# Expert layers in steps of 256 rows, with the weights as stationary operand

## The chip, the core and the metric

One core of one Trainium2 chip runs the whole program. Its engines each work through a queue of their own and wait for each other through semaphores: TensorE (PE; its weight loads are shown as PEld), VectorE (DVE), ScalarE (ACT), GpSimd (POOL), and SyncE (SP), which here only issues DMAs. The metric is the device time of one execution in microseconds (us).

## What is computed

The reference embeds 16 images (49 patches each) and 16 texts (128 tokens each), runs a test-time-training attention over each pair's 177 tokens, and then a mixture of experts: 2832 tokens, 8 experts, the best 2 of them per token. Only the expert layer matters here. In the reference's words, cut to the core:

```
tokens = layernorm(h) * gamma + beta               # width 192
gates  = top-2 softmax weights, 0 elsewhere        # [T, 8]
h = silu(einsum('td,edf->etf', tokens, w1))        # w1: 8 x 192 x 768
y = einsum('etf,efd->etd', h, w2)                  # w2: 8 x 768 x 192
out = residual + einsum('te,etd->td', gates, y)
```

The kernel computes only the two chosen experts of each token.

## The kernel before, in words

The program has four stages, one after the other, each an own block of instruction streams: the front (patch and text embedding), the attention (`attention_stage`), the routing (`route_stage`) and the experts (`expert_stage`).

**Routing.** Every token gets two places in a list that is sorted by expert. The list is cut into slots of P = 128 rows; each expert's part is padded to whole slots, which makes SLOTS = 52. TensorE forms, from one-hot tables that VectorE, GpSimd and ScalarE write in eight rounds (`rows_of`, `slots_of` L1262 and L1267, `gates_of`, `fill` L1534), for each slot the rows to be read (`slot_row`) and the gates (`slot_gate`); `slot_expert` names the slot's expert. The normalised tokens go to a table in DRAM (193 wide; the last column is the token's own row number), the residuals to the output.

**Experts.** One step handles one slot. The buffers alternate between two halves, u = s % 2. In the order of the data:

- GpSimd gathers 128 rows of the table by an indirect DMA (`gather`, L1583), three steps ahead.
- TensorE turns them (`turn_x`, L1705 and L1706), two transposes, as the width 192 is 128 + 64.
- ScalarE takes the result out of PSUM and applies the norm's scale and shift (`take_x`, L1618 and L1619).
- VectorE splits x (`split_x`, L1649 to L1656) into an upper part, rounded to the type f32r, and a lower part, the rest. The 64 leftover rows hold both parts one above the other.
- TensorE computes the hidden layer (`up`, L1718). x is the stationary operand, the weights stream: two halves of 384 columns, each the sum of five products (upper x by upper and lower weights, lower x by upper weights, and the two of the leftover rows).
- ScalarE applies Silu to all 768 columns (`hidden`, L1626).
- TensorE turns the result, six transposes of 128 x 128 (`turn_h`, L1728), VectorE copies it out (`take_hT`, L1662).
- TensorE computes the output (`down`, L1737): six products in full f32, each of which shows as two records of 192 columns.
- VectorE multiplies by the gate (`result`, L1673), GpSimd adds the rows to the output by an indirect DMA (`add_rows`, L1592), after the adding DMA before it has landed.

The streams' order is written by hand. TensorE's step s is turn_h(s), up(s+1), turn_x(s+2), down(s); VectorE's is take_hT(s), the output's row numbers (`result_meta`), split_x(s+2), result(s); ScalarE's is hidden(s+1), take_x(s+2); GpSimd's is gather(s+3), add_rows(s). The middle steps run in a loop of two.

**Weights.** w1 is split into upper and lower parts before the experts start: during the attention stage SP loads it in 16 pieces (`load_up`), and GpSimd splits each with two casts and two subtractions (`split_up`, L737 to L747), into the four tensors `upA_hi`, `upA_lo`, `upB_hi`, `upB_lo`. w2 (`down_w`) is loaded by SP at the end of the routing (L1231).

**Attention.** Eight steps, in which VectorE has long chains of products (L884 to L957; L916 is one, L933 comes once per step).

Of the kernel before, what the change touches and what calls it, by code (L numbers as in the profile page):

```python
# [15 lines left out]
B, SEQ, DM, PATCHES = 16, 128, 192, 49  # L16
P = 128
PAIRS = B // 2
TILES = 3 * PAIRS
LO = DM - P  # L20
# [10 lines left out]
SLOTS = (2 * B * TOKENS + EXP * (P - 1)) // P  # L31
MAXT = (B * TOKENS + P - 1) // P
# [9 lines left out]
def early_fusion(nc: bass.Bass, win, w5, gb5, tok_b, ids, ids_next, link, wte, txt_gb, wprojT, wvalT, woutT,  # L42
# [29 lines left out]
    with whole:  # L72
# [12 lines left out]
        def front_stage(ctx):  # L85
# [5 lines left out]
            def spare(rows, *shape):  # L91
                nonlocal at
                n = 1
                for d in shape:
                    n *= d
                view = room[0:rows, at:at + n].bitcast(f32)
# [552 lines left out]
        def attention_stage(ctx):  # L649
# [26 lines left out]
            PART = FF // 2  # L676
            up, up_in, split, turn = sb("up", [P, 2, 2, PART]), [sem("up_in0"), sem("up_in1")], sem("split"), sem("turn")
# [19 lines left out]
            def _(sp):  # L697
# [4 lines left out]
                def load_up(n, u):  # L702

                    if late(n, 2):
                        sp.wait_ge(split, n * 4 - 4)
                    f = ds(n * PART, PART)
                    sp.dma_start(up[:, u, 0], fw1[0:P, f]).then_inc(up_in[u], 16)

                    sp.dma_start(up[0:LO, u, 1], fw1[P:DM, f]).then_inc(up_in[u], 16)
                    sp.dma_start(up[LO:P, u, 1], fw1[P:DM, f]).then_inc(up_in[u], 16)  # L710
                pairwise(sp, EXP * FF // PART, load_up)
# [3 lines left out]
            def _(pool):  # L715
# [16 lines left out]

                def split_up(n, u):
                    c = ds(n * PART, PART)
                    pool.wait_ge(up_in[u], (n // 2) * 48 + 48 if isinstance(n, int) else n * 24 + 48 - 24 * u)
                    pool.sem_inc(turn, 1)
                    nc.gpsimd.tensor_copy(upA_hi[:, c], up[:, u, 0]).then_inc(split, 1)  # L737

                    pool.wait_ge(split, n * 4 + 1)
                    pool.sem_inc(turn, 1)  # L740
                    nc.gpsimd.tensor_copy(upB_hi[:, c], up[:, u, 1]).then_inc(split, 1)
                    pool.wait_ge(split, n * 4 + 2)
                    pool.sem_inc(turn, 1)
                    nc.gpsimd.tensor_tensor(upA_lo[:, c], up[:, u, 0], upA_hi[:, c].bitcast(f32), SUB).then_inc(split, 1)
                    pool.wait_ge(split, n * 4 + 3)
                    pool.sem_inc(turn, 1)
                    nc.gpsimd.tensor_tensor(upB_lo[:, c], up[:, u, 1], upB_hi[:, c].bitcast(f32), SUB).then_inc(split, 1)  # L747
                    pool.wait_ge(split, n * 4 + 4)
                    pool.sem_inc(turn, 1)
                pairwise(pool, EXP * FF // PART, split_up)  # L750
# [410 lines left out]
        def route_stage(ctx):  # L1161
# [20 lines left out]
            iota_e, iota_s, iota_k = sb("iota_e", [P, EXP]), sb("iota_s", [P, SLOTS]), sb("iota_k", [P, MAXT])  # L1182
# [7 lines left out]
            of_row, of_slot = sb("of_row", [P, BUF, 2, 3, P]), sb("of_slot", [P, BUF, 2, 3, 2, SLOTS])  # L1190
            in_slot = sb("in_slot", [P, BUF, 2, 3, SLOTS])
# [25 lines left out]
            def _(sp):  # L1217
# [13 lines left out]
                sp.dma_start(down_w[:], fw2.rearrange("p (e c d) -> p e c d", e=EXP, c=FC)).then_inc(experts_in, 16)  # L1231
# [5 lines left out]
            def _(pool):  # L1237
# [4 lines left out]
                for n, (dst, pattern, start, down) in enumerate((  # L1242
                        (back_e, [[-1, EXP]], EXP, 0), (iota_e, [[1, EXP]], 0, 0), (iota_s, [[1, SLOTS]], 0, 0), (iota_k, [[P, MAXT]], 0, 0),
# [660 lines left out]
```

## Time and profile before

| | |
|---|---|
| median of 3 runs | 677.76 us (677.23 to 678.54) |
| profiled execution, its own time | 675.91 us |
| its span, first to last instruction | 674.1 us, 12274 instructions |
| busy, share of the span | PE 91%, PEld 74%, DVE 60%, ACT 34%, POOL 37% |
| TensorE's mean granted clock, share of full speed | 0.972 |
| HBM | 28.07 MB read, 9.76 MB written |

Busy time of TensorE counts a multiply from its start to its modelled end; as multiplies are pipelined, two records overlap. The pace of a group is therefore read from starts: the distance of two starts over the number of instructions between them. A mean duration of 0.331 us with starts 0.171 us apart is usual here. "xN" on a line of the timeline says that N instructions are merged into it, and the time is from the first one's start to the last one's end. A name such as `all_room` is the memory in which the split weights lie.

### The profile page before, as it was taken

To read this page: it belongs to the slowest core of one execution; us is meant where nothing else is said; L and a number is where in the kernel's file an instruction comes from. 1 tells how busy PE (TensorE), PEld (TensorE's weight loads), DVE (VectorE), ACT (ScalarE), POOL (GpSimd) and SP (SyncE) were. 2 spreads that over 40 slices of the span, in tenths; PEclk is the share of its full clock that TensorE was granted. 3 is DMA by queue.
4 is the path that set the end of the run, shared out by engine and by line. 5 is a ranking of instruction groups with operands and counts; after the bars stand their busy time and mean duration, and the time that the engine had idled before them with its cause. 6 is when DMAs were issued, how large, how long until landed. Compare 5 with 4: busy or idle time off the path is not lost. (4 is left out here: it accounts for less than half of the span.)

```text
span 674.1 us, 12274 instructions
## 1 busy us (share of the span) xinstructions
PE 610.9 (91%) x3368; PEld 496.3 (74%) x3369; DVE 407.1 (60%) x1126; ACT 226.2 (34%) x496; POOL 251.7 (37%) x261
## 2 busy tenths in 40 slices
PE   6799899999899999998797679999999999999993
PEld 2355577976687887865484559988889989989883
DVE  3486768570879888885567924554554554554551
ACT  1224332033545454540381523223323322323320
POOL 6511342016777300000100723545545545545542
PEclk9999999998999999999896889999999999999998
DMA  6996000003222000000167001222222222222210
GB/s 152 220 234 175 24 1 1 1 21 104 77 88 71 23 1 0 0 1 0 49 218 286 1 24 22 37 41 35 41 41 35 35 39 35 41 41 35 40 23 0
DMA packets 28650, 39.00 MB, mean 58 GB/s; under 512 B 6443, under 2 KB 24703, under 8 KB 28495
## 3 DMA queue, kind: packets, MB, share of 16 engines
q1 hardware_dynamic: 17310, 26.04, 13.6%
q0 software_dynamic: 10752, 11.08, 10.2%
q10 hardware_dynamic: 560, 1.55, 0.9%
q8 instruction: 14, 0.23, 0.2%
q14 instruction: 14, 0.11, 0.1%
HBM read 28.07 MB, written 9.76 MB: 56 GB/s over the span
## 5 line engine op out<-in xcount | busy, mean ns | idle before, releaser
L1592 POOL DMA_INDIRECT out_h<-exp_ys,exp_into x52 | 82.8, 1592 | 119.5 <-DVE exp_ys L1673 115.0
L1737 PE MATMUL ps<-down_w,exp_hT 128*128 x624 | 113.3, 331 | 1.6 <-DVE exp_hT L1662 1.1
L1737 PEld LDWEIGHTS ps<-down_w,exp_hT 128*128 128x128 f32 x624 | 100.0, 190 | 6.5 <-issue 4.0
L1626 ACT ACTIVATE exp_hs<-ps 128x768 f32<-128x768 f32 x52 | 42.2, 811 | 181.6 <-PE ps L1718 181.6
L1649 DVE COPY exp_meta<-exp_xs 128x1 f32<-128x1 f32 x52 | 8.0, 154 | 122.7 <-ACT exp_xg L1619 122.7
L1718 PE MATMUL ps<-all_room,exp_xA_hi 128*128 x208 | 58.5, 362 | 7.2 <-DVE exp_xB L1656 5.1
L1583 POOL DMA_INDIRECT exp_xs<-table,exp_row x52 | 51.5, 990 | 25.0 <-issue 15.4
L1718 PE MATMUL ps<-all_room,exp_xB 128*128 x208 | 53.3, 337 | 0.0
L1662 DVE COPY exp_hT<-ps 128x768 f32<-128x768 f32 x52 | 49.3, 949 | 2.9 <-PE ps L1728 2.8
L1718 PEld LDWEIGHTS ps<-all_room,exp_xA_hi 128*128 128x128 f32 x208 | 35.0, 187 | 18.9 <-issue 18.6
L1728 PE MATMUL ps<-all_ident,exp_hs 128*128 128x128 f32 x312 | 42.6, 273 | 0.9 <-ACT exp_hs L1626 0.9
L1728 PEld LDWEIGHTS ps<-all_ident,exp_hs 128*128 128x128 f32 x312 | 37.3, 141 | 2.3 <-ACT exp_hs L1626 1.2
L1718 PEld LDWEIGHTS ps<-all_room,exp_xB 128*128 128x128 f32 x208 | 37.6, 188 | 0.0
L1238 POOL MEMSET route_rt_lo<- 64x8 f32 x1 | 0.1, 99 | 100.2 <-POOLq L1798 100.2
L1048 PE MATMUL ps<-att_wall_hi,ttt_xt_hi 128*128 128x192 f32 (+1 forms) x144 | 35.9, 330 | 0.7 <-ACT ttt_xt_lo L774 0.7
L1049 PE MATMUL ps<-att_wall_lo,ttt_xt_lo 65*128 65x192 f32 (+1 forms) x144 | 35.6, 328 | 0.0
L1718 PE MATMUL ps<-all_room,exp_xA_lo 128*128 x104 | 35.0, 336 | 0.0
L1618 ACT ACTIVATE exp_xg<-ps,all_fgb 128x128 f32<-128x128 f32 x52 | 23.5, 453 | 12.7 <-PE ps L1706 12.7
L1048 PEld LDWEIGHTS ps<-att_wall_hi,ttt_xt_hi 128*128 128x128 f32 x144 | 24.8, 189 | 2.1 <-ACT ttt_xt_lo L774 1.5
L211 POOL TENSOR_TENSOR front_xm<-front_xb,early_mask 128x193 f32<-128x193 f32 x16 | 9.2, 574 | 45.5 <-PE ps L578 39.0
L1673 DVE TENSOR_SCALAR exp_ys<-ps,all_slot_gate 128x192 f32<-128x192 f32 x52 | 21.7, 418 | 7.0 <-PE ps L1737 5.4
L1049 PEld LDWEIGHTS ps<-att_wall_lo,ttt_xt_lo 65*128 65x128 f32 x144 | 25.6, 189 | 0.0
(372 smaller groups left out, 1340.4 us busy)
## 6 DMA issues: line engine op xcount, KB each, us to landing
down_w<-in_fw SPq DMA_DIRECT2D x1, 4608.0 KB, 14.8
all_room<-in_win SPq DMA_DIRECT2D x8, 480.0 KB, 31.8
all_room<-in_w SPq DMA_DIRECT2D x5, 720.0 KB, 15.9
ttt_up<-in_fw SPq DMA_DIRECT2D x16, 192.0 KB, 2.4
ttt_up<-in_fw SPq DMA_DIRECT2D x32, 96.0 KB, 2.6
table<-route_xs SPq DMA_DIRECT2D x8, 289.5 KB, 3.1
out_h<-all_h SPq DMA_DIRECT2D x16, 96.0 KB
front_later<-early_tok ACTq DMA_DIRECT2D x4, 378.0 KB
```

What stands on the lines that cost most here:

```text
L211: nc.gpsimd.tensor_tensor(xm[:, u], xb[:, u], mask[:, b:b + 1].to_broadcast([P, DM + 1]), MUL).then_inc(masked_out, 1)
L1048: nc.tensor.matmul(ps[:, slot, 0:n], xt_hi[:, u, tile_cols(k)], wall_hi[:, c], start=True, stop=False)
L1049: return nc.tensor.matmul(ps[:, slot, 0:n], xt_lo[:, u, tile_cols(k)], wall_lo[:, c], start=False, stop=True)
L1583: pool.indirect_dma_start(out=xs[:, u], out_offset=None, in_=table, in_offset=bass.IndirectOffsetOnAxis(ap=row[:, u:u + 1], axis=0)).then_ ...
L1592: pool.indirect_dma_start(out=acc, out_offset=bass.IndirectOffsetOnAxis(ap=into[:, u:u + 1], axis=0), in_=ys[:, u], in_offset=None, comput ...
L1618: nc.scalar.activation(xg[:, u, 0], psb[:, XC:XC + P], ACT.Identity, bias=fgb[:, 1, 0:1], scale=fgb[:, 0, 0:1])
L1626: nc.scalar.activation(hs[:, u].rearrange("p (b f) -> p b f", b=2), psb[:, 1024 * u:1024 * u + 1024].rearrange("p (b f) -> p b f", b=2)[:, ...
L1662: nc.vector.tensor_copy(hT[:, u].rearrange("p (b c) n -> p b (c n)", b=2), psb[:, HTC:HTC + 1024].rearrange("p (b f) -> p b f", b=2)[:, :, ...
L1673: nc.vector.tensor_scalar(ys[:, u], psb[:, YC:YC + DM], slot_gate[:, ds(s, 1)], None, MUL).then_inc(y_ready, 1)
L1718: last = nc.tensor.matmul(psb[:, o:o + HALF], x, w[:, ds(e * FF + HALF * b, HALF)], start=(n == 0), stop=(n == len(parts) - 1))
L1728: last = nc.tensor.transpose(psb[:, o:o + P], hs[:, u, P * c:P * c + P], ident[:])
L1737: last = nc.tensor.matmul(psb[:, YC:YC + DM], hT[:, u, c], down_w[:, ds(e, 1), c].rearrange("p a d -> p (a d)"), start=(c == 0), stop=(c = ...
```

## The change

The slots become 256 rows long (`WIDE`), so SLOTS is 30 and each slot consists of two parts of 128 rows (`PARTS` = 60 columns in the routing's tables, where 52 were). One step now gathers two parts with two indirect DMAs, turns them with four transposes, and takes and splits x at 256 columns.

In `up` the operands change sides: a block of 128 x 128 weights is stationary and the 256 rows of x stream. The hidden layer then lies in PSUM with its 768 features across partitions, six chunks of 256 columns in three banks, as `down` wants it: `turn_h` and `take_hT` are gone, and `hidden` writes `hT` itself with three Silus of 512 columns. `down` runs once for each part; its PSUM is now double. `result` multiplies both parts in one instruction, and `add_rows` issues two adding DMAs.

w1 is no longer split for all experts ahead. It is loaded unsplit, with four large DMAs at the start of the attention stage (w2 among them), and GpSimd's `split_up` is gone. Each step splits its own expert's weights a step ahead: ScalarE copies the upper parts (`upper_weights`, two instructions of 768 columns), VectorE subtracts (`lower_weights`, two of 768 columns). Both read the expert's number into a register first.

The new orders are: TensorE up(s+1), turn_x(s+2), down(s); ScalarE upper_weights(s+2), hidden(s+1), take_x(s+2); VectorE lower_weights(s+2), result_meta(s), split_x(s+2), result(s).

The diff, cut to its core:

```diff
-SLOTS = (2 * B * TOKENS + EXP * (P - 1)) // P
-MAXT = (B * TOKENS + P - 1) // P
+WIDE = 2 * P
+SLOTS = (2 * B * TOKENS + EXP * (WIDE - 1)) // WIDE
+PARTS = 2 * SLOTS
+MAXT = (B * TOKENS + WIDE - 1) // WIDE
...
-                pairwise(sp, EXP * FF // PART, load_up)
+                for dst, src in ((upA, fw1[0:P]), (upB[0:LO], fw1[P:DM]), (upB[LO:P], fw1[P:DM])):
+                    sp.dma_start(dst, src).then_inc(experts_in, 16)
+                sp.dma_start(down_w, fw2.rearrange("p (e c d) -> p e c d", e=EXP, c=FC)).then_inc(experts_in, 16)
...
-                pairwise(pool, EXP * FF // PART, split_up)
...
+                    for k in range(2):
+                        pool.sem_inc(turn, 1)
+                        pool.indirect_dma_start(out=xs[:, u, k], out_offset=None, in_=table,
+                                                in_offset=bass.IndirectOffsetOnAxis(ap=row[:, u, k:k + 1], axis=0)).then_inc(x_in[u], 16)
...
+                def upper_weights(s, u):
+
+                    if late(s, 2):
+                        act.wait_ge(h_ps, (s - 1) * BANKS)
+                    e = act.value_load(slot_expert[0:1, ds(s, 1)], min_val=0, max_val=EXP - 1)
+                    nc.scalar.copy(wA_hi[:, u], upA[:, ds(e * FF, FF)]).then_inc(upper_ready, 1)
+                    nc.scalar.copy(wB_hi[:, u], upB[:, ds(e * FF, FF)]).then_inc(upper_ready, 1)
+
                 def hidden(s, u):
...
+                        act.wait_ge(y_ps, s - 1)
+                    for b in range(BANKS):
+                        act.wait_ge(h_ps, s * BANKS + b + 1)
+                        nc.scalar.activation(hT[:, u, 2 * b:2 * b + 2], psb[:, HC + 512 * b:HC + 512 * b + 512].rearrange("p (c n) -> p c n", c=2),
+                                             ACT.Silu).then_inc(hT_ready, 1)
...
+                def lower_weights(s, u):
+                    e = dve.value_load(slot_expert[0:1, ds(s, 1)], min_val=0, max_val=EXP - 1)
+                    dve.wait_ge(upper_ready, s * 2 + 1)
+                    nc.vector.tensor_tensor(wA_lo[:, u], upA[:, ds(e * FF, FF)], wA_hi[:, u].bitcast(f32), SUB)
+                    dve.wait_ge(upper_ready, s * 2 + 2)
+                    nc.vector.tensor_tensor(wB_lo[:, u], upB[:, ds(e * FF, FF)], wB_hi[:, u].bitcast(f32), SUB).then_inc(w_ready, 1)
...
                 def up(s, u):
-                    e = of_slot(s)
+                    pe.wait_ge(w_ready, s + 1)
                     pe.wait_ge(xT_ready, s + 1)
-                    if late(s, 2):
-                        pe.wait_ge(h_ready, s - 1)
-                    for b in range(2):
-                        o = 1024 * u + 512 * b
-                        parts = ((xA_hi[:, u], upA_hi), (xA_hi[:, u], upA_lo), (xA_lo[:, u], upA_hi),
-                                 (xB[:, u], upB_hi), (xB[:, u], upB_lo))
-                        for n, (x, w) in enumerate(parts):
-                            last = nc.tensor.matmul(psb[:, o:o + HALF], x, w[:, ds(e * FF + HALF * b, HALF)],
+                    for c in range(FC):
+
+                        if late(s, 1) and c % 2 == 0:
+                            pe.wait_ge(hT_ready, (s - 1) * BANKS + c // 2 + 1)
+                        o = HC + WIDE * c
+                        parts = ((wA_hi, xA_hi), (wA_lo, xA_hi), (wA_hi, xA_lo), (wB_hi, xB), (wB_lo, xB))
+                        for n, (w, x) in enumerate(parts):
+                            last = nc.tensor.matmul(psb[:, o:o + WIDE], w[:, u, P * c:P * c + P], x[:, u],
                                                     start=(n == 0), stop=(n == len(parts) - 1))
...
+                    for k in range(2):
+                        y = YC + 512 * u + DM * k
+                        for c in range(FC):
+                            last = nc.tensor.matmul(psb[:, y:y + DM], hT[:, u, c, P * k:P * k + P],
...
                 def step(s, u):
-                    turn_h(s, u)
                     if more(s, 1):
                         up(s + 1, 1 - u)
```

## Rows read from the trace of the kernel before

**Rows 1.** Windows by stage: us, busy time of each engine (instructions), clock, DMA

```profile
399.60:664.20 264.60, 255.63 (x1556) 235.89 (x1556) 133.12 (x461) 77.83 (x154) 130.76 (x101) 1.00 0.23 35
```

**Rows 2.** Waits in the expert stage: us in total, times, longest us

```profile
PE ps L1718 <- DVE exp_xB L1656: 5.1, 23, 0.8
```

**Rows 3.** Timeline of PE, one expert step: start us, us, engine, line, operation

```profile
504.51 0.61 PE L1718 MATMUL ps<-all_room,exp_xA_hi 128*128 x2 [0.17 <-DVE exp_xB L1656]
...
504.96 0.34 PE L1718 MATMUL ps<-all_room,exp_xA_lo 128*128 x1
...
505.83 0.34 PE L1718 MATMUL ps<-all_room,exp_xA_lo 128*128 x1
...
506.36 0.27 PE L1705 MATMUL ps<-all_ident,exp_xs 128*128 128x128 f32 x1
...
506.60 2.21 PE L1737 MATMUL ps<-down_w,exp_hT 128*128 x12
...
508.65 0.82 PE L1728 MATMUL ps<-all_ident,exp_hs 128*128 128x128 f32 x6
...
509.54 0.44 PE L1718 MATMUL ps<-all_room,exp_xA_hi 128*128 x1
```

**Rows 4.** Timeline of PE, front stage, 64 to 66 us

```profile
64.55 1.06 PE L569 MATMUL ps<-front_qe 128*128 128x128 f32 x8
...
65.44 0.49 PE L577 MATMUL ps<-front_later,front_xm 128*128 128x192 f32 x2
```

**Rows 5.** Groups of ACT by line and form: busy us, mean ns, idle before

```profile
L1626 ACT ACTIVATE exp_hs<-ps 128x768 f32<-128x768 f32 x52 | 42.2, 811 | 181.6 <-PE ps L1718 181.6
...
L279 ACT ACTIVATE front_sq<-ps 128x512 f32<-128x512 f32 x1 | 0.6, 597 | 1.3 <-PE ps L563 1.3
...
L1295 ACT ACTIVATE route_ft_hi<-ps,all_fgb 128x384 f32<-128x384 f32 x8 | 5.4, 670 | 3.6 <-PE ps L1496 3.5
```

**Rows 6.** Timeline of DVE, expert step and end of the routing

```profile
503.05 0.15 DVE L1649 COPY exp_meta<-exp_xs 128x1 f32<-128x1 f32 x1 [2.33 <-ACT exp_xg L1619]
...
504.08 0.28 DVE L1656 TENSOR_TENSOR exp_xB<-exp_xg,exp_xB 64x128 fp32r<-64x128 f32 x1
...
370.89 0.95 DVE L1461 TENSOR_TENSOR route_of_row<-route_iota_r,route_place 128x768 f32<-128x768 f32 x1
```

**Rows 7.** Groups of POOL (busy us, mean ns), and DMA issues (us to landing)

```profile
L1592 POOL DMA_INDIRECT out_h<-exp_ys,exp_into x52 | 82.8, 1592 | 119.5 <-DVE exp_ys L1673 115.0
...
exp_xs<-table,exp_row POOLq DMA_INDIRECT x52, 2.7
```

**Rows 8.** Timeline at the start of the expert stage

```profile
395.01 0.96 POOL L1583 DMA_INDIRECT exp_xs<-table,exp_row  x1 [0.30 <-issue]
...
399.61 0.61 PE L1718 MATMUL ps<-all_room,exp_xA_hi 128*128 x2 [0.76 <-DVE exp_xB L1656]
```

**Rows 9.** Timeline of the end

```profile
665.55 1.55 POOL L1592 DMA_INDIRECT out_h<-exp_ys,exp_into  x1 [2.46 <-DVE exp_ys L1673]
```

**Rows 10.** Timeline of DVE, attention stage

```profile
171.76 1.44 DVE L893 TENSOR_TENSOR ttt_gz<-ttt_xz,att_gam 128x576 f32<-128x576 f32 x1
...
178.02 1.40 DVE L916 TENSOR_TENSOR ttt_tz<-ttt_xz,ttt_sx 128x576 f32<-128x576 f32 x1
...
205.51 0.42 DVE L933 TENSOR_TENSOR ttt_w1n_hi<-ps,all_con 128x256 f32<-128x256 f32 x1 [0.40 <-PE ps L1086]
...
224.01 0.42 DVE L933 TENSOR_TENSOR ttt_w1n_hi<-ps,all_con 128x256 f32<-128x256 f32 x1 [0.55 <-PE ps L1086]
...
234.04 0.76 DVE L916 TENSOR_TENSOR ttt_tz<-ttt_xz,ttt_sx 128x576 f32<-128x576 f32 x1
...
241.86 0.42 DVE L933 TENSOR_TENSOR ttt_w1n_hi<-ps,all_con 128x256 f32<-128x256 f32 x1 [0.64 <-PE ps L1086]
```

**Rows 11.** The page: DMA issues, KB each, us to landing

```profile
down_w<-in_fw SPq DMA_DIRECT2D x1, 4608.0 KB, 14.8
```

**Rows 12.** Groups of POOL by line and form, routing

```profile
L1262 POOL TENSOR_TENSOR route_of_slot<-route_in_slot,route_taken 128x312 f32<-128x312 f32 x8 | 8.9, 1115 | 42.7 <-DVE route_in_slot L1459 40.6 <-POOL route_of_slot L1267 2.0
```

More of the change, by code:

```diff
@@ L95, in spare @@
                     n *= d
-                view = room[0:rows, at:at + n].bitcast(f32)
+                view = room[0:rows, at:at + n]
                 at += n
@@ L1635, in step @@
                 def step(s, u):
+                    if more(s, 2):
+                        upper_weights(s + 2, u)
                     if more(s, 1):
@@ L1701, in turn_x @@
                 def turn_x(s, u):
-                    pe.wait_ge(x_in[u], (s // 2) * 16 + 16 if isinstance(s, int) else s * 8 + 16 - 8 * u)
+                    pe.wait_ge(x_in[u], (s // 2) * 32 + 32 if isinstance(s, int) else s * 16 + 32 - 16 * u)
                     if late(s, 1):
                         pe.wait_ge(xg_ready, s)
-                    nc.tensor.transpose(psb[:, XC:XC + P], xs[:, u, 0:P], ident[:])
-                    nc.tensor.transpose(psb[0:LO, XC + P:XC + 2 * P], xs[:, u, P:DM], ident[:]).then_inc(xT_ps, 1)
+                    for k in range(2):
+                        nc.tensor.transpose(psb[:, XC + P * k:XC + P * k + P], xs[:, u, k, 0:P], ident[:])
+                        last = nc.tensor.transpose(psb[0:LO, XC + WIDE + P * k:XC + WIDE + P * k + P], xs[:, u, k, P:DM], ident[:])
@@ L1720, in up @@
-                    last.then_inc(h_ps, 1)
-                def turn_h(s, u):
-                    pe.wait_ge(h_ready, s + 1)
-                    if late(s, 1):
-                        pe.wait_ge(hT_ready, s)
-                    for c in range(FC):
-                        o = HTC + 512 * (c // 3) + P * (c % 3)
-                        last = nc.tensor.transpose(psb[:, o:o + P], hs[:, u, P * c:P * c + P], ident[:])
-                    last.then_inc(hT_ps, 1)
+                    for c in range(FC):
[5 more added lines that the diff above has]
+                            last = nc.tensor.matmul(psb[:, o:o + WIDE], w[:, u, P * c:P * c + P], x[:, u],
+                                                    start=(n == 0), stop=(n == len(parts) - 1))
+                        if c % 2 == 1:
+                            last.then_inc(h_ps, 1)
@@ L1731, in down @@
                 def down(s, u):
                     e = of_slot(s)
-                    pe.wait_ge(hT_ready, s + 1)
-                    if late(s, 1):
-                        pe.wait_ge(y_ready, s)
-                    for c in range(FC):
-                        last = nc.tensor.matmul(psb[:, YC:YC + DM], hT[:, u, c], down_w[:, ds(e, 1), c].rearrange("p a d -> p (a d)"),
-                                                start=(c == 0), stop=(c == FC - 1))
+                    pe.wait_ge(hT_ready, s * BANKS + BANKS)
@@ new lines, in down @@
+                    if late(s, 2):
+                        pe.wait_ge(y_ready, s - 1)
+                    for k in range(2):
+                        y = YC + 512 * u + DM * k
+                        for c in range(FC):
+                            last = nc.tensor.matmul(psb[:, y:y + DM], hT[:, u, c, P * k:P * k + P],
+                                                    down_w[:, ds(e, 1), c].rearrange("p a d -> p (a d)"),
+                                                    start=(c == 0), stop=(c == FC - 1))
@@ L1755, in early_fusion @@
         slot_expert = sb("slot_expert", [P, SLOTS], i32)
[L1757 removed]
+        slot_row, slot_gate = sb("slot_row", [P, PARTS + 4], i32), sb("slot_gate", [P, PARTS])
         fgb = sb("fgb", [P, 2, 2])
         h_st, h_mv = sb("h_st", [P, TILES, 6]), sb("h_mv", [P, TILES, 2])
[L1762 to L1763 removed]
+        room = sb("room", [P, 4 * EXP * FF])
+        upA, upB = (room[:, n * EXP * FF:(n + 1) * EXP * FF] for n in range(2))
+        down_w = room[:, 2 * EXP * FF:2 * EXP * FF + EXP * FC * DM].rearrange("p (e c d) -> p e c d", e=EXP, c=FC)
         table = nc.dram_tensor("table", (TILES * P + P, ROW), f32).ap()
@@ L1799, in early_fusion @@
                 attention_stage(ctx)
-        down_w = whole.enter_context(nc.sbuf_tensor("down_w", [P, EXP, FC, DM], f32))
         with ExitStack() as ctx:
```

136 lines of the change are left out of this document (52 added, 84 removed).

## The prediction, made before the changed kernel was run

> **What bounds the kernel now.** I read first the windows by stage. In the expert stage's 264.6 us from the first up-multiply to the last down-multiply, TensorE is busy 255.63 us, VectorE 133 and ScalarE 78 [rows 1]: the stage is TensorE's. The waits say the same from the other side: the only wait of TensorE on another engine that repeats is for the split of x, 5.1 us in 23 of 52 steps [rows 2]. Then the timeline of TensorE over one step of 128 rows [rows 3]. It lasts 509.54 - 504.51 = 5.03 us and contains:
> - up, 10 multiplies of 384 columns: from the third (504.96) to the eighth (505.83) five of them take 0.87 us, 0.174 each, 1.74 in all;
> - turn_x, 2 transposes: 0.24;
> - down, 6 multiplies of 192 columns in two passes each, 12 records: 506.60 to 508.65, 0.171 each, 2.05;
> - turn_h, 6 transposes: recorded 0.82 as a group, of which one takes 0.27 as those of turn_x do, so (0.82 - 0.27)/5 = 0.11 apart, 0.66.
> That is 4.69; the other 0.34 lies at the joints, mostly before up. 52 steps at 5.03 make 261.6, the first step's waits bring it to 264.6.
>
> **The new step on TensorE.** 30 steps take the place of 52, so 7680 rows are computed in place of 6656. Per step, up becomes 6 chunks by 5 parts = 30 pairs of weight load and multiply, 256 columns wide; down 2 x 6 x 2 = 24 records; turn_x 4 transposes; turn_h goes. Only the up pair has no row of its own. From above: 0.174, the pair of today, if something other than the columns sets it [rows 3]. From below: the pair cannot be expected under what a 128-column load with a short multiply shows. That is L569 in the front stage, f32 with 128 columns per pass: eight pairs from 64.55 to 65.44, 0.111 each [rows 4]. I take 0.112, near the lower end. The reason: today's multiply of 384 columns in f32r keeps the pace of down's 192 columns in f32 (0.174 and 0.171), so an f32r column costs half an f32 pass column, and 256 of them equal the 128 of L569. A step is then 30 x 0.112 + 4 x 0.11 + 24 x 0.171 + 0.36 = 3.36 + 0.44 + 4.10 + 0.36 = 8.26 us, 30 steps 247.8. Gain: 264.6 - 247.8 = 16.8 us. Each 0.01 us on the pair costs 30 x 30 x 0.01 = 9 us; at 0.174 the stretch is 303.6, a loss of 39.
>
> Looked at as work: turn_h gives 52 x 0.66 = 34 us back, the 15% more rows take some 21 of it in up and down, the rest is joints.
>
> **What lies beside TensorE.** ScalarE per step: two copies of 768 columns (nearest row the Silu of 768, 0.81 each) 1.62; three Silus of 512 (a 512-column activation from PSUM took 0.60) 1.8; two activations of 256 columns, bounded above by the 0.67 that the same form takes at 384, so about 0.56 each, 1.1 [rows 5]. Sum 4.5 of 8.26. VectorE: two subtractions of 768 columns, 0.95 each by the comparison of that width, 1.9; split_x, today 503.05 to 504.36 = 1.31 at 128 columns, four of its six instructions wider by 128 columns at 0.95/768 us each, 1.31 + 4 x 0.16 = 1.95; the gated result about 0.6; into 0.15 [rows 6]. Sum 4.6. GpSimd: two scatters of 1.59 and two gathers of 0.96 to 1.0, 5.2, with issue gaps 6.4 [rows 7]. None reaches 8.26.
>
> The order within a step is the test. up gets new waits (for the weights' lower parts, and at chunks 0, 2 and 4 for the Silu that empties that bank), and turn_x and down are queued behind it. The Silus are done 0.75 us after the up before, more than a down earlier. After up, TensorE has turn_x and down, 4.5 us and joints, until it wants the next split_x. In that time: last Silu 0.15 + 0.60, both activations of x 1.0, split_x 1.95, some 0.15 for semaphores: 3.85. About 0.8 us is left over. The subtraction of the weights stands ahead of split_x on VectorE, but follows the result of the step before, which ends when up begins: 0.6 + 1.9 + 0.5 = 3.0 us, while up itself runs 3.4. The weights' upper parts are copied on ScalarE straight after the activations of x, during down. So both weight edits cost nothing, hidden behind down and up; if that cover is gone, VectorE's part shows at 1.9 us a step. The register reads that ScalarE and VectorE now make each step are not in the trace; TensorE's are, within its joints, so I bound one by 0 and 0.4 us and take 0.2: inside the spare time of both engines. Gathers: the buffer of step s+2 is freed by split_x(s), a whole step before the rows are wanted; two gathers and 2.7 us of landing [rows 7] end about 2.5 us early. Behind a scatter that waits, a gather can be held on GpSimd, but a scatter has a full step of 8.26 us for the landing before it.
>
> **Before and after the steps.** Start: the second gather is issued at 395.01, 0.30 us after the first, which is 1.3 us for each; the first up is at 399.61 [rows 8]. Four gathers now come before the second transpose, which TensorE does ahead of the first up: the last is issued 2 x 1.3 us later; with 2.7 us of landing, the transposes and the first split, up starts near 402, and the second up waits 0.4 us for its weights and x. +2.6 us (0 to 5). End: the steps end at 664.2 [rows 1], the last scatter is issued at 665.55 [rows 9], held after its result (0.42 us) for the scatter before it; that wait of about 0.9 falls with longer steps, a second scatter adds 1.9: +1.0.
>
> **Attention stage.** GpSimd no longer splits the weights there. While it does, the two-input product L916 takes 1.40 us, without it 0.76 [rows 10]. From one L933 to the next the step that is under way with it takes 224.01 - 205.51 = 18.50 us, the one after 241.86 - 224.01 = 17.85; the step before them loses less, some 0.2. That is 0.8 us in two steps. In VectorE's first chain, for which TensorE waits, five such instructions are longer (the one at 171.76 by 0.68, the L916 at 178.02 by 0.64), together about 2.3. I take -3.0; bounds -1 (the steps alone) and -4.5 (all instructions so lengthened in the stage). The four large loads that replace the small ones carry 10.5 MB; at the 14.8 us that down_w's 4.5 MB took [rows 11] they need 35 us and have over 200. That down_w's load leaves the route stage saves nothing: no wait for it stands in the list that [rows 2] is from.
>
> **Route stage.** GpSimd's product over slots goes from 312 to 360 columns, 1.115 to about 1.28, eight times, in a loop that GpSimd and VectorE both fill [rows 12]; the product behind it grows as well. With less work in counting tiles: +1.5 (0 to 2.5).
>
> **Sum.** 2.6 - 16.8 + 1.0 - 3.0 + 1.5 = -14.7. The profiled execution took 675.91 us (span 674.1 and 1.8 around it); that makes 661.2. The median of the runs shown is 677.76, 1.85 above it, so 663.0 is predicted.
>
> **Rivals.**
> 1. The up pair does not follow its columns (slower). There are 900 weight loads where there were 520. If the load of an f32r weight block sets the pace at 0.174, a step is 10.1 us and the time 663 + 56 = 719. For it: both pairs around 0.17 have a 128-column load, and 0.174 at 384 f32r columns is a little more than 1.5 x 0.111 = 0.167. Against: L569 carries the same load at 0.111. It decides from 0.128 up, where the 14.7 us are gone. 0.17, most of it above 0.14.
> 2. The chain Silu, activations, split_x ends after down. It has 0.8 us spare. Were split_x's two subtractions and the weights' held up as L916 was by GpSimd, at 1.40/0.76, the chain grows by some 1.8, the step by 1.0: 693. Break-even is a step 0.5 longer. Against: while GpSimd issues its indirect DMAs today, split_x keeps to 1.31. 0.11.
> 3. The weights are not split a step ahead: ScalarE sits in its queue at the Silus until up's last chunks, and the copies come late, so that up waits for VectorE. Half of VectorE's 1.9 us each step gives 663 + 28 = 691, a delay of the first steps alone 666. 0.05.
> 4. Load and multiply one after the other. A pair would be two times 0.111, a step 11.6, the time 762. L569, with both inside 0.111 us, excludes it nearly. 0.01. Beside it stands a rule of the Trainium skill, "TensorE: Matmul & The Clock Gate", Part 3 (The mechanism): a weight load overlaps with running multiplies only when they use different row groups. Here all loads use all rows, and the trace disagrees: 0.111 us for load and multiply of 128 columns.
>
> **How the numbers follow.** The forecast holds 0.66, with a range of its own of 654 to 672 (pair 0.110 to 0.121, attention and route between their bounds). Rival 1 has 0.17, of which 0.04 still gains; rival 2 0.11, 0.03 gaining; rival 3 0.05, 0.02 gaining; rival 4 0.01. Faster by over 0.2% (what a measurement of this kernel can tell): 0.75; within it 0.04; slower 0.21. The low end, 650, takes the joints as half and attention at its best; the high end, 690, reaches into rivals 2 and 3 and to a pair of 0.142. Outside are 0.05 below and about 0.14 above.
>
> **What would show it.** Records of up 0.11 apart over 30 of them and a step of 8.2 us on TensorE bear the main term out; 0.12 or more, or a repeated wait of up for VectorE, would make it wrong. L916 at 0.76 throughout confirms attention; the first up near 402 - 3 + 1.5 = 400.5 the start.

## The result, and the profile after

The changed kernel takes 650.74 us (median of 4 runs, 649.23 to 652.94), the one before beside it 677.98: ratio 0.960, 95% interval 0.957 to 0.964. Predicted were 663.0, in a range of 650 to 690. So it is faster, and by 12 us more than predicted. The profiled execution took 652.23 us, against 675.91 for that of before: -23.7.

The expert stage first: the window from the first up to the last down (its row ends with clock, DMA share and GB/s), and the first of TensorE's groups for up in it (busy us, mean ns | idle before).

```profile
402.90:640.00 237.10, 237.06 (x1732) 236.91 (x1732) 116.87 (x291) 123.12 (x205) 160.88 (x114) 1.00 0.27 42
```

```profile
L1716 PE MATMUL ps<-exp_xA_hi,exp_wA_hi 128*128 128x256 f32 x180 | 54.7, 304 | 0.4 <-DVE exp_xB L1655 0.4
```

TensorE is busy in 237.06 of 237.10 us; before it was in 255.63 of 264.60 [rows 1]. In 30 steps up (L1716) waits for VectorE once, 0.4 us; before, in 23 of 52 [rows 2]. One step on TensorE, and around it on VectorE:

```profile
505.76 4.07 PE L1729 MATMUL ps<-all_room,exp_hT 128*128 x24
509.53 0.42 PE L1716 MATMUL ps<-exp_xA_hi,exp_wA_hi 128*128 128x256 f32 x1
509.79 0.28 PE L1716 MATMUL ps<-exp_xA_hi,exp_wA_lo 128*128 128x256 f32 x1
...
513.13 0.29 PE L1716 MATMUL ps<-exp_xB,exp_wB_lo 128*128 128x256 f32 x1
513.26 0.27 PE L1702 MATMUL ps<-all_ident,exp_xs 128*128 128x128 f32 x1
...
513.69 4.07 PE L1729 MATMUL ps<-all_room,exp_hT 128*128 x24
```

```profile
507.16 0.17 DVE L1648 COPY exp_meta<-exp_xs 128x2 f32<-128x2 f32 x1 [1.84 <-ACT exp_xg L1596]
...
508.37 0.42 DVE L1655 TENSOR_TENSOR exp_xB<-exp_xg,exp_xB 64x256 fp32r<-64x256 f32 x1
509.98 0.56 DVE L1666 TENSOR_TENSOR exp_ys<-ps,all_slot_gate 128x384 f32<-128x384 f32 x1 [1.20 <-PE ps L1729]
510.92 0.96 DVE L1639 TENSOR_TENSOR exp_wA_lo<-all_room,exp_wA_hi 128x768 fp32r<-128x768 f32 x1 [0.38 <-issue]
511.80 0.95 DVE L1641 TENSOR_TENSOR exp_wB_lo<-all_room,exp_wB_hi 128x768 fp32r<-128x768 f32 x1
```

The step lasts 513.69 - 505.76 = 7.93 us: down 3.77 to the first up, up 3.73, turn_x 0.43. The pairs of up stand (513.13 - 509.79)/28 = 0.119 apart; only the first takes 0.26. The records of down stand 0.163 apart in the trace, 3.91 for 24, so that 0.14 of the 0.26 belongs to down and 0.119 to the first pair. So 3.57 + 0.43 + 3.91 = 7.91 is paced work (the instructions at the distances of their starts), and some 0.01 to 0.02 is left for joints, the time between one kind of multiply and the next; the prediction counted 0.34 of that in the step of before [rows 3]. split_x ends at 508.79, before up starts, and the weights' subtractions run under up.

The time by stage, in us of the profiled executions:

| | before | after | change | predicted |
|---|---|---|---|---|
| to the end of attention | 327.70 | 325.42 | -2.3 | -3.0 |
| routing | 65.0 | 68.75 | +3.75 | +1.5 |
| start of the steps, to the first up | 6.91 | 8.77 | +1.9 | +2.6 |
| steps | 264.6 | 237.2 | -27.4 | -16.8 |
| end | 9.9 | 10.3 | +0.4 | +1.0 |
| sum | | | -23.65 | -14.7 |

The start of the steps (TensorE and GpSimd), which answers to [rows 8]:

```profile
394.17 4.53 PE L1690 MATMUL ps<-all_con,all_ones 128*128 128x512 f32 x10 [0.75 <-PEq L1793]
399.53 0.30 PE L1702 MATMUL ps<-all_ident,exp_xs 128*128 128x128 f32 x1 [0.83 <-DMA exp_xs<-table,exp_row]
...
401.89 0.33 PE L1702 MATMUL ps<-all_ident,exp_xs 128*128 128x128 f32 x1 [1.74 <-DMA exp_xs<-table,exp_row]
...
402.94 0.36 PE L1716 MATMUL ps<-exp_xA_hi,exp_wA_hi 128*128 128x256 f32 x1 [0.39 <-DVE exp_xB L1655]
```

As predicted, the second transposes wait for the last of four gathers (2.36 us behind the first transposes), then the first up for the split.

Two questions: why the steps gave 10.6 us more than predicted, and why the routing lost 2.25 more.

### The profile page after: what moved, and what is told of

Same layout as the page of the kernel before. It is cut to its first block and busy times, and to the rows that moved or that the text cites. A ratio compares the mean times of both kernels' runs of the same rounds, so it can differ in the third digit from the quotient of the medians.

```text
span 650.4 us, 11231 instructions
## 1 busy us (share of the span) xinstructions
PE 597.5 (92%) x3548; PEld 500.2 (77%) x3549; DVE 389.1 (60%) x959; ACT 274.5 (42%) x551; POOL 232.2 (36%) x213
## 5 line engine op out<-in xcount | busy, mean ns | idle before, releaser
L1729 PE MATMUL ps<-all_room,exp_hT 128*128 x720 | 121.8, 326 | 0.0
L1729 PEld LDWEIGHTS ps<-all_room,exp_hT 128*128 128x128 f32 x720 | 116.3, 190 | 0.0
L1613 ACT ACTIVATE exp_hT<-ps 128x512 f32<-128x512 f32 x90 | 53.7, 598 | 105.0 <-PE ps L1716 104.9
L1716 PE MATMUL ps<-exp_xA_hi,exp_wA_hi 128*128 128x256 f32 x180 | 54.7, 304 | 0.4 <-DVE exp_xB L1655 0.4
L1716 PE MATMUL ps<-exp_xB,exp_wB_lo 128*128 128x256 f32 x180 | 50.9, 283 | 0.0
L1716 PE MATMUL ps<-exp_xB,exp_wB_hi 128*128 128x256 f32 x180 | 50.9, 283 | 0.0
L1716 PE MATMUL ps<-exp_xA_lo,exp_wA_hi 128*128 128x256 f32 x180 | 50.8, 282 | 0.0
L1716 PE MATMUL ps<-exp_xA_hi,exp_wA_lo 128*128 128x256 f32 x180 | 50.7, 282 | 0.0
L1716 PEld LDWEIGHTS ps<-exp_xA_hi,exp_wA_hi 128*128 128x128 f32 x180 | 34.4, 191 | 0.6 <-issue 0.6
L1716 PEld LDWEIGHTS ps<-exp_xB,exp_wB_lo 128*128 128x128 f32 x180 | 34.4, 191 | 0.0
L1716 PEld LDWEIGHTS ps<-exp_xA_hi,exp_wA_lo 128*128 128x128 f32 x180 | 34.4, 191 | 0.0
L1716 PEld LDWEIGHTS ps<-exp_xA_lo,exp_wA_hi 128*128 128x128 f32 x180 | 34.3, 191 | 0.0
L1716 PEld LDWEIGHTS ps<-exp_xB,exp_wB_hi 128*128 128x128 f32 x180 | 34.3, 191 | 0.0
```

The costliest lines, as they stand in the source:

```text
L1613: nc.scalar.activation(hT[:, u, 2 * b:2 * b + 2], psb[:, HC + 512 * b:HC + 512 * b + 512].rearrange("p (c n) -> p c n", c=2), ACT.Silu).th ...
L1716: last = nc.tensor.matmul(psb[:, o:o + WIDE], w[:, u, P * c:P * c + P], x[:, u], start=(n == 0), stop=(n == len(parts) - 1))
L1729: last = nc.tensor.matmul(psb[:, y:y + DM], hT[:, u, c, P * k:P * k + P], down_w[:, ds(e, 1), c].rearrange("p a d -> p (a d)"), start=(c = ...
```

## Experiments on the steps

### Was the joint of the old step the chain for x? (e1, e8)

In the kernel before, the 10 pairs of 0.174, 12 records of down at 0.163, 6 turn_h and 2 turn_x come to 4.6 us; the 49 distances of its turn_x from step to step, the first two left out, have a mean of 5.06. About 0.46 per step, 24 us in 52 steps, is joints. The first kernel gives the chain for x (turn_x, take_x, split_x) more time by starting it ahead of up, on TensorE and on ScalarE.

```diff
 def step(s, u):                 # TensorE, kernel before
     turn_h(s, u)
+    if more(s, 2):
+        turn_x(s + 2, u)
     if more(s, 1):
         up(s + 1, 1 - u)
-    if more(s, 2):
-        turn_x(s + 2, u)
     down(s, u)
```

> The kernel before, with one thing reordered: TensorE turns x(s+2) ahead of up(s+1), and ScalarE takes it ahead of the Silu; nothing else changes. Theory A (the joints of the old step, 0.34 us, were TensorE waiting for the chain Silu, activations of x, split_x): that chain now starts 2 us earlier, the step falls from 5.03 us to 4.7 to 4.8, 52 steps gain 12 to 17 us, some 662 to 666. Theory B (the joints are TensorE's own cost at changes of operand or register reads): the step stays within 0.05 of 5.03, 675 to 680.

Measured: 706.91 us, ratio 1.042 (1.039 to 1.046). Both theories missed: it is 28 us slower. GpSimd's and TensorE's timelines show a new wait:

```profile
501.34 1.59 POOL L1592 DMA_INDIRECT out_h<-exp_ys,exp_into  x1 [3.97 <-DVE exp_ys L1673]
503.24 0.99 POOL L1583 DMA_INDIRECT exp_xs<-table,exp_row  x1 [0.30 <-issue]
```

```profile
505.92 0.33 PE L1705 MATMUL ps<-all_ident,exp_xs 128*128 128x128 f32 x1 [0.90 <-DMA exp_xs<-table,exp_row]
...
510.89 0.82 PE L1728 MATMUL ps<-all_ident,exp_hs 128*128 128x128 f32 x6
511.55 0.27 PE L1705 MATMUL ps<-all_ident,exp_xs 128*128 128x128 f32 x1
...
511.69 0.60 PE L1718 MATMUL ps<-all_room,exp_xA_hi 128*128 x2
```

The gather stands behind the scatter in GpSimd's queue, and the scatter waits for the result of down. At 503.24 the gather starts at last, and its rows land 2.7 us later, at the turn_x of 505.92. That closes a loop: down, result, scatter, gather, landing, turn_x. Every second step of e1 waits in it (0.90 here), and the distance of its turn_x has a mean of 5.68 us. The joint, though, is gone where rows are there: turn_h 510.89, turn_x 511.55, up 511.69, without a gap. So the second kernel also issues each gather one step earlier, ahead of the scatter:

```diff
 def step(s, u):                 # GpSimd, on top of the edit above
-    if not isinstance(s, int) or s + 3 < SLOTS:
-        gather(s + 3, 1 - u)
+    if not isinstance(s, int) or s + 4 < SLOTS:
+        gather(s + 4, u)
     add_rows(s, u)
```

> The kernel before, with turn_x(s+2) ahead of up(s+1) as in e1_before_x_early, and each gather issued one step earlier, ahead of the scatter that waits for down. Theory A (the joint ahead of up in the old step is the end of the chain for x, and e1_before_x_early got slower only because its gather, issued behind a scatter that waits for down, landed late): no wait for rows is left, the step is its paced work of 1.74 + 0.24 + 1.97 + 0.66 = 4.61 us and at most 0.1 more, 52 steps take 240 to 245 in place of 264.6, and the time is 653 to 660, near the changed kernel's. Theory B (the joint belongs to the change from one kind of multiply to the next on TensorE): the step stays at 4.95 to 5.1 us, the time at 672 to 680.

Measured: 654.18 us (652.42 to 654.90), ratio 0.965 (0.963 to 0.967). Theory A holds. TensorE's timeline, and its window from the first up:

```profile
503.96 0.82 PE L1729 MATMUL ps<-all_ident,exp_hs 128*128 128x128 f32 x6
504.61 0.27 PE L1706 MATMUL ps<-all_ident,exp_xs 128*128 128x128 f32 x1
...
504.75 0.60 PE L1719 MATMUL ps<-all_room,exp_xA_hi 128*128 x2
...
506.59 2.11 PE L1738 MATMUL ps<-down_w,exp_hT 128*128 x12
508.54 0.82 PE L1729 MATMUL ps<-all_ident,exp_hs 128*128 128x128 f32 x6
```

```profile
399.59:640.00 240.41, 238.04 (x1553) 236.01 (x1554) 139.73 (x461) 83.57 (x154) 130.81 (x101) 1.00 0.26 39
```

From turn_h to turn_h the step is 508.54 - 503.96 = 4.58 us in all but the first and the last: the paced work and nothing else. The old form of the step, without wider steps and without weights as stationary operand, thus gives 23.4 us. On the same chip the changed kernel gave 24.4 (e10 below: 653.21, 648.04 to 654.84), so the two do not differ clearly. Moving the gathers alone was not run, but in the kernel before no wait for rows stands among TensorE's waits in the steady steps. The joints were the wait for split_x and what followed from it: in the old order the chain from the end of turn_x to that of split_x (506.58 to 509.39 around [rows 3], and 0.15 to the start of up) stands beside one down and one turn_h, which end at 509.31. It is late by 0.23 us there; the rest of the 0.46 lies at the starts of up and down behind that wait, and goes with it. The last instruction of that split_x in the kernel before, which ends at 509.39:

```profile
509.11 0.28 DVE L1656 TENSOR_TENSOR exp_xB<-exp_xg,exp_xB 64x128 fp32r<-64x128 f32 x1
```

e8 keeps the register read at the head of up, so the read isn't the joint either.

This also says what the change did. Its paced work, 30 x 7.91 = 237.3 us, is nearly that of the old steps, 52 x 4.6 = 239. What it removed in turn_h it pays in rows. Its gain in the steps came from a down of 3.9 us, beside which the chain ends in time, as the next experiment and e4 bear out.

### How much time the chain has left (e5)

Each kernel adds subtractions of 768 columns (0.958 us each, 0.88 from start to start) to split_x of the changed kernel, one or two, whose results nothing uses.

```diff
     dve.drain()
+    for i in range(1):          # 2 in the second kernel
+        nc.vector.tensor_tensor(spin[:, u, i], upA[:, 0:FF], upB[:, 0:FF], SUB)
     nc.vector.tensor_tensor(xA_lo[:, u], xg[:, u, 0], xA_hi[:, u].bitcast(f32), SUB)
```

> The changed kernel with one more VectorE subtraction of 768 columns (0.9 us) inside split_x, its result unused. Theory A (the chain behind up ends 0.7 us before the next up, as the trace has it): the step grows by 0.2 us to about 8.15, the time by some 6 us. Theory B (the chain has 2 us or more of room): nothing.

> As the run before, with two such subtractions (1.8 us). Theory A: the step grows by 1.1 us to 9.0, the time by some 33 us. Theory B: nothing, or less than 5 us.

Measured: 665.15 and 693.53 us, one execution each. Theory A holds in kind. The step on TensorE, with one addition and with two:

```profile
504.89 4.07 PE L1732 MATMUL ps<-all_room,exp_hT 128*128 x24
513.20 4.07 PE L1732 MATMUL ps<-all_room,exp_hT 128*128 x24
```

```profile
509.00 4.07 PE L1732 MATMUL ps<-all_room,exp_hT 128*128 x24
514.10 0.38 PE L1719 MATMUL ps<-exp_xA_hi,exp_wA_hi 128*128 128x256 f32 x1 [1.04 <-DVE exp_xB L1658]
518.24 4.07 PE L1732 MATMUL ps<-all_room,exp_hT 128*128 x24
```

Over the steps, the first few left out, the means are 8.28 and 9.17, 0.35 and 1.24 above 7.93 and somewhat more than the 8.15 and 9.0 expected. 0.88 - 0.35 and 1.76 - 1.24 give the same spare time, 0.53 us, where 0.8 was predicted. Beyond it every 0.88 us on VectorE costs 0.89 per step. Rival 2 of the prediction was thus half a microsecond away.

### Is the pair set by its columns or by its load? (e3)

Up streams only 128 of its 256 columns; the second 128 rows' hidden layer is left out, and down takes the first rows' in its place, so all counts stay. The Silus shrink with it, which the cut below does not show.

```diff
-last = nc.tensor.matmul(psb[:, o:o + WIDE], w[:, u, P * c:P * c + P], x[:, u],
+last = nc.tensor.matmul(psb[:, o:o + P], w[:, u, P * c:P * c + P], x[:, u, 0:P],
```

> The changed kernel, but up streams only the first 128 of the 256 columns, and the second part of each step is computed from the first part's hidden layer (so half of the rows come out wrong). Theory A (at 256 columns the pair of 0.119 us is set by the columns, with a floor by the weight load just below): the pair falls only to 0.110 to 0.113, step 7.65 to 7.75. Theory B (the weight load sets it): the pair stays at 0.119. Theory C (no floor): 0.06 to 0.07, step about 6.3.

Measured: 649.38 us (one execution). The steady step on TensorE:

```profile
504.87 0.27 PE L1716 MATMUL ps<-exp_xA_hi,exp_wA_hi 128*128 128x128 f32 x1
504.98 0.28 PE L1716 MATMUL ps<-exp_xA_hi,exp_wA_lo 128*128 128x128 f32 x1
...
506.45 4.07 PE L1729 MATMUL ps<-all_room,exp_hT 128*128 x24
...
514.11 4.07 PE L1729 MATMUL ps<-all_room,exp_hT 128*128 x24
```

The pairs come 0.111 apart and the step takes 7.66, as theory A has it: half the columns save 0.27 us of 7.93. 0.111 is also the pace of L569 in f32 with 128 columns [rows 4] and of every transpose, so no pair with a 128-column load took less here. At 256 columns the pair is 0.119, at 384 0.174 [rows 3]: by these three points the columns set it from about 256 on. The whole kernel did not get the 0.27 x 28 = 7.6 us, mainly because its first two steps ran at half the clock (below).

### Do the splits of the weights cost anything? (e2)

The weights are split for the first two steps only; later steps use these weights, so the products of other experts are left out.

```diff
-                    if more(s, 2):
-                        upper_weights(s + 2, u)
...
-                    if more(s, 2):
-                        lower_weights(s + 2, u)
```

> The changed kernel, but the weights are split only for the first two steps; all later steps use those two (so the experts' weights are the wrong ones from step 2 on). Theory A (the splitting in the steps is hidden): step as in the changed kernel, 7.93 us within 0.05, the time the same within 0.3%. Theory B (it costs TensorE something, by waits or by slower scatters of GpSimd that hold VectorE): a step shorter by 0.1 us or more, 3 us and more off the time.

Measured: 653.28 us (651.15 to 657.33), ratio 0.962 (0.959 to 0.966), no less than the changed kernel's. Two downs follow each other at 510.85 and 518.78, 7.93 apart as with the splits:

```profile
510.85 4.07 PE L1725 MATMUL ps<-all_room,exp_hT 128*128 x24
518.78 4.07 PE L1725 MATMUL ps<-all_room,exp_hT 128*128 x24
```

VectorE has 65.6 us of work in the stage in place of 116.9 and ScalarE 80.9 in place of 123.1, and none of it reaches the end. The prediction's zero for both edits holds.

### The new form in steps of 128 rows (e4)

WIDE becomes 128 in place of 256, with 52 steps, and all that follows from it.

```diff
-WIDE = 2 * P
+WIDE = P
```

> The changed kernel with steps of 128 rows: 52 steps, operands as in the changed kernel, everything per step for one part of 128 rows. Theory A (a pair of weight load and multiply has a floor near 0.11 us, so it needs 256 columns to pay): up stays at 30 x 0.112 to 0.12 = 3.4 to 3.6 us for half the rows, a step is 3.4 + 0.22 + 12 x 0.163 = 5.6 us or more, the stretch of the steps 290 us or more, and the kernel is slower than before: 695 to 730. Theory B (pairs cost by columns alone): 30 x 0.06 = 1.8, a step 4.0, the stretch 208, the time some 625.

Measured: 750.51 us, ratio 1.107 (1.100 to 1.113), more than either theory wanted. TensorE's timeline:

```profile
506.68 2.12 PE L1730 MATMUL ps<-all_room,exp_hT 128*128 x12
509.31 0.32 PE L1717 MATMUL ps<-exp_xA_hi,exp_wA_hi 128*128 128x128 f32 x1 [0.51 <-DVE exp_xB L1656]
...
512.95 2.12 PE L1730 MATMUL ps<-all_room,exp_hT 128*128 x12
```

A step such as this takes 6.27: 3.34 for 30 pairs that half the rows don't make cheaper (0.111 in place of 0.119), 0.24 for turn_x, 1.97 for down, and some 0.7 in which up waits for split_x, since the down that covers the chain is again the short one. Both things that the change needs its 256 rows for are visible here: one load serves twice the rows, and the cover is doubled.

## Experiments on the routing and attention

### The routing's clock (e6, e9, e10)

In after's profile the routing goes from 325.38, where GpSimd begins it, to GpSimd's first slot product (the L1262 of [rows 12]) at 374.29 in 48.9 us; before it was 327.66 to 371.16, 43.5. The granted clock differs in that stretch, 332 to 346 us: first after, then before.

```profile
332.00:346.00 14.00, 14.00 (x52) 10.65 (x52) 5.37 (x12) 9.04 (x20) 0.00 (x0) 0.51 0.57 174
```

```profile
332.00:346.00 14.00, 13.09 (x82) 10.43 (x82) 9.23 (x21) 12.47 (x26) 0.00 (x0) 0.88 0.64 203
```

TensorE is busy throughout and gets 52 instructions done in place of 82: it runs at the lower level, 1.2 GHz, and all wait for it. The experiment adds two fill multiplies (of results nothing uses) where the routing starts.

```diff
-                keep_warm(3)
+                keep_warm(5)
```

> The changed kernel with five instead of three spare multiplies at the start of the routing, which fill 1.7 us of the 2.4 us in which TensorE sits idle there before its granted clock falls to half for some 15 us in the profiled run. Theory A (that stretch at half clock is what the routing lost, and what makes runs of the changed kernel differ by 3 us): all runs near the fast ones, 646 to 649. Theory B (the clock there doesn't matter for the time, or falls anyway): runs spread as before over 649 to 653.

Measured: 649.36 us (648.16 to 652.25), between the two theories. The routing's first slot product starts 369.78 - 326.49 = 43.3 us behind its begin, and the clock is 1.00:

```profile
332.00:346.00 14.00, 12.80 (x93) 10.54 (x92) 8.49 (x20) 12.73 (x26) 0.00 (x0) 1.00 0.73 223
```

But e3, whose routing is that of the changed kernel line for line, also has 1.00 and 370.35 - 327.14 = 43.2. So the fills aren't shown as the reason. e9 adds fills at the begin of the routing and between the first transposes of the expert stage; e10 is the changed kernel again, on the same chip.

```diff
+                fills(6, 512)           # five before
 ...
                     turn_x(0, 0)
+                    fills(2, 512)
                     turn_x(1, 1)
+                    fills(1, 256)
                     up(0, 0)
```

> The changed kernel with more fill multiplies on TensorE where it idles: five in place of three at the start of the routing, six in place of five and three more between the first transposes at the start of the expert steps. Theory A (the half clock of the routing and of the first steps, which comes in some executions and not in others, follows the idle TensorE ahead of it): routing to its first slot product takes 43.3 us in place of 48.9, the first step 8.3, the time is 645 to 648 with a spread below 2 us. Theory B (the half clock comes whatever TensorE did there): the time keeps its 649 to 653.

> The changed kernel once more, beside e9_warm_both on the same chip. Both theories expect 649 to 653; a profile in which the routing takes 43.3 us to its first slot product, in place of the 48.9 of the first profile, would show with the same program that the granted clock, and not the code, makes the 5.6 us.

Measured: e9 649.98 us (647.39 to 654.50), e10 653.21 (648.04 to 654.84). The window of e10 is that of the first profile once more; e9's has a clock of 1.00 throughout.

```profile
332.00:346.00 14.00, 13.91 (x51) 10.56 (x52) 5.54 (x13) 9.10 (x19) 0.00 (x0) 0.52 0.58 176
```

The profiled e9 does what A says: 42.8 us to the first slot product, a first step of 8.29 (which after has too, 8.31). Its six executions, however, still spread over 7 us, as e10's do, so B isn't refuted either: the fills' effect on the time is not settled, 650 against 653 with overlapping ranges. What is shown is the size. Over the profiles with the new routing, the time from its begin to its first slot product is 42.8 to 43.3 where the clock is 1.00 from 332 to 346 us (e3, e6, e9), 46.6 where it is 0.81 there (e7), and 48.9 to 50.5 where it is lower for longer (after, e2, e4, both of e5, e10). Both profiles with more fills have 1.00 there; of the eight without them one has, e3. Among e10's six executions the four longer ones (652.5 to 654.8) show a mean clock of 0.967 to 0.971, the two shorter (648.0 and 649.0) 0.974 and 0.979, as that difference would have it. At a whole clock the routing with 60 parts of 128 rows thus takes no longer to that point than before's 43.5, and 62.7 to 63.2 in all against before's 65.0. But the old routing ran at 0.88 in that stretch in all its three profiles (before, e1, e8), so what the two cost at one clock is not shown.

The first steps come out both ways too: e3's first two took 13.46 and 10.17 us in place of 8.3 and 7.9, at a clock of 0.54 from 398 to 416.

```profile
398.00:416.00 18.00, 17.60 (x80) 17.29 (x81) 7.46 (x19) 9.26 (x17) 3.86 (x4) 0.54 0.09 23
```

There TensorE had been nearly idle from 396 to 398 (0.27 of 2 us); after had the same idle time, 0.26 of 2 us from 400 to 402, and kept its 1.00. The idle time alone doesn't decide it.

### What GpSimd's splitting costs in the attention (e7)

The changed kernel with the 16 loads and GpSimd's splitting of before put back into the attention stage, their results into a tile that nothing reads; the kernel's own loads stay.

```diff
+                pairwise(sp, EXP * FF // PART, load_up)
...
+                pairwise(pool, EXP * FF // PART, split_up)
```

> The changed kernel with the old work put back on GpSimd and SP in the attention stage: the 16 loads and splits of the weights, whose results go to a spare tile that nobody reads. Theory A (GpSimd's products lengthen VectorE's with two inputs): the long products are back at 1.40 us, the attention stage ends 2 to 3 us later, the time grows by as much. Theory B (the stage's 2.3 us come from elsewhere, the clock or the loads): no later end, time the same within 1 us.

Measured: 653.77 us (650.69 to 656.00). VectorE's products of that stage (L879 and L890 in after; here L911 and L922), first after, then e7:

```profile
204.70 0.42 DVE L907 TENSOR_TENSOR ttt_w1n_hi<-ps,all_con 128x256 f32<-128x256 f32 x1 [0.64 <-PE ps L1060]
...
214.59 0.76 DVE L890 TENSOR_TENSOR ttt_tz<-ttt_xz,ttt_sx 128x576 f32<-128x576 f32 x1
...
222.28 0.42 DVE L907 TENSOR_TENSOR ttt_w1n_hi<-ps,all_con 128x256 f32<-128x256 f32 x1 [0.64 <-PE ps L1060]
```

```profile
206.65 0.42 DVE L939 TENSOR_TENSOR ttt_w1n_hi<-ps,all_con 128x256 f32<-128x256 f32 x1 [0.55 <-PE ps L1092]
211.09 1.40 DVE L911 TENSOR_TENSOR ttt_tz<-ttt_gz,ttt_xz 128x576 f32<-128x576 f32 x1
217.91 1.00 DVE L922 TENSOR_TENSOR ttt_tz<-ttt_xz,ttt_sx 128x576 f32<-128x576 f32 x1
226.47 0.42 DVE L939 TENSOR_TENSOR ttt_w1n_hi<-ps,all_con 128x256 f32<-128x256 f32 x1
```

With the splitting, products are stretched to 1.40 us again (the L879 of after took 0.76) and that step takes 19.8 us in place of 17.6. When the stage starts differs from profile to profile before either edit bears on it, so I count from VectorE's first reduction for the variance in the stage (169.31 in before, 168.78 in after, 170.54 in e7) to where GpSimd begins the routing: 158.2 to 158.4 us in the three profiles of the old attention (before, e1, e8), 156.6 to 156.7 in nine of the changed, 159.0 in e7. So the splitting costs 1.7 us by its removal and 2.4 by e7 (with both sets of loads in flight); -3.0 was more than either. Theory A holds in the stage; the whole time does not resolve it, 653.77 beside 650.74 and 653.21 (e10).

## Why the prediction was right and wrong

The direction came out right because TensorE sets the end of the expert stage and the up pair follows its columns down to 0.119; at the 0.174 of rival 1 the kernel would have been slower. But of the 27.4 us in the steps the paced work gave some 2 (239 against 237.3), and the joints with the first waits the rest. By the prediction's own terms its 16.8 us were 6.9 of paced work (52 x 4.69 against 30 x 7.90), 6.9 of joints (52 x 0.34 against 30 x 0.36) and 3.0 of first waits. Its remark that the added rows take some 21 us in up and down is a slip: its terms give 30 x 7.46 - 52 x 3.79 = 26.7. That 650.74 lies in the range, 0.74 above its low end, is partly luck: the low end took the joints as half, they were nearly nothing, and the pair and the routing erred the other way. Two of the four executions took 649.2.

Rival 1 (0.174) is excluded by the trace, rival 3 by e2. Rival 4 too: in e3 and after, doubling the columns adds 0.008 us to a pair, so load and multiply overlap although all loads use all rows. By the rule of the Trainium skill that the prediction weighed, "TensorE: Matmul & The Clock Gate", Part 3 (The mechanism), they would not, and the time would be the 762 of rival 4; the measurement decides, 0.119. The same page, Part 2 (Step-by-step), says that a load into the background weight buffer is pulled ahead of running multiplies; with that the trace agrees: the load of 509.67 (0.19 us) starts while the multiply of 509.53 (0.42) is under way.

The step that failed is the joints. The prediction took 0.36 us per step over from the old step into the new, 10.8 us in 30 steps, as if they were a cost of changing from one kind of multiply to the next. They were a wait for split_x, and the changed kernel has none after the first: 0.01 to 0.02. The sign stood in the profile: [rows 2] names that wait, but its 5.1 us count only the idle time behind the modelled ends of the multiplies, and so it seemed small. The same list has a larger line, in which the weight loads of up sit idle for no cause that the profile names; before and e8:

```profile
PEld ps L1718 <- issue: 18.6, 49, 1.0
```

```profile
PEld ps L1719 <- issue: 1.6, 2, 1.0
```

The reorder takes it away as well. The split of x ended at 504.36 [rows 6], 0.15 us before up at 504.51 [rows 3], and one step on at 509.39 before 509.54: the same distance, the mark of a queue that starts when its input comes. Had I written the old step as its chain beside down and turn_h, 2.96 us beside 2.73, the joint would have shown as a lateness, and also that a mere reordering could take it away.

Of the other terms of the sum:

- The pair of up: 0.112 taken, 0.119 measured; +6.3 us. 0.112 is the pace at 128 columns; the argument from f32 columns put 256 at the floor, and they are just above it.
- down: 0.171 taken from one step, whose run held part of a joint; 0.163 measured; -5.8 us. Part of the joint was thus carried over as pace of down as well.
- Sum for the step: 8.26 taken, 7.93 measured. 30 x 0.33 is 9.9 of the 10.6 us that the steps gave beyond the forecast.
- The chain's spare time: 0.8 taken, 0.53 by e5. Down was shorter than taken, and split_x too (1.63, not 1.95).
- Start and end: +1.9 against +2.6, inside its bounds of 0 to 5, and +0.4 against +1.0, which had none.
- Attention: -2.3 in the profiled pair, of which 0.5 lies ahead of VectorE's first reduction in the stage; -1.75 is the stage's own, within the bounds of -1 to -4.5. It is not where the prediction saw it. The longer products of the first chain, priced at 2.3, cost nothing: the first L933 (L907 in after) stands 18.0 us behind that reduction in both profiles. The distances from one L933 to the next, priced at 0.8, give 1.74.
- Routing: +3.75 against +1.5, past its bound of 2.5. The product of 360 columns takes 1.16 to 1.19 us but for the first (1.28 taken), but what was mis-sized is another thing: 5.4 us more to the first slot product, at a clock of 0.51 where before had 0.88. The prediction priced instructions by one clock in both profiles. Part came back at the end of the routing, where before had 0.73 (380 to 392.7 us) and after 0.99: from the last slot product to the first fill 5.0 us before, 3.1 after.

What stays open is why the clock falls in some executions of the routing and not in others; the same routing code came out both ways, and two or more fills did not end the spread.

## What to carry to other kernels

A gap of 0.2 or 0.3 us that repeats at the same place of a loop is to be read as a late input until the trace shows otherwise: write its chain beside the work that covers it, and try the order of the queues first; here the order alone, the gathers' included, gave 23.4 us. When a transfer is moved to an earlier use, the queue that issues it has to move as well, or the loop closes through that queue (e1, +28 us, and with the gather a step earlier -23). Before a form is credited with a gain, set its paced work beside that of the old: 237.3 us against 239 here.

## What the runs showed of the hardware that I had not expected

- A weight load of 128 columns with its multiply in f32r comes at 0.111 us for 128 columns (e3, e4), 0.119 for 256 (after) and 0.174 for 384 [rows 3]. Going from 128 to 256 columns is almost free.
- A stretch near the lower clock level (0.51 over 14 us in after, 1.2 GHz) makes the routing 5.6 to 7.2 us longer to its first slot product, and it comes and goes between executions of the same routing code. The changed kernel's ten executions spread over 648.0 to 654.8 us, which is about that much.
- The scatter's time on GpSimd grew from 1.59 us [rows 7] to a mean of 1.78 in the new steps; its queue had room for it.
